# A new order of steps for five engines: attention and a mixture of experts in one kernel

## What was changed

The plan lists the same steps in another order, and with it go the bank pairs that the score units take and the products that use bank 6. The order was drawn up with a longer duration assumed for the coefficient products (CB), and with KO held to the first wait of GpSimd in which it stood, behind the first two transfers of the fourth stack filling (FI.3). No instruction changes; the functions of the five engines and the loads stay as they were. The diff of the plan is cut to its head and to its second batch half.

```diff
@@ PLAN_TEXT @@
-PJ.0.0 PJ.0.2 PJ.0.3 PJ.0.1 PH.0.1 PJ.0.4 PH.0.0 PL.0.0 FI.0.0 PJ.1.4 PL.0.1 FI.0.1 PJ.1.0 FI.0.2 PJ.1.1
-FI.1.0 FI.1.1 PJ.1.5 FI.1.2 PJ.0.6 PH.1.2 PH.1.0 PL.1.2 PJ.0.5 PL.1.0 PJ.0.7 PH.0.2 PL.0.2 PJ.1.2 PH.0.3
-PL.0.3 FI.2.0 S1.0.0 FI.2.1 S1.0.1 MX.0.0 S1.0.2 FI.2.2 PJ.1.3 ZS.0.0 MX.0.1 VP.1.0 PH.1.1 PL.1.1 S1.0.3
-ZS.0.1 S1.0.4 MX.0.2 VP.0.0 MX.0.3 VP.1.1 ZS.0.2 VP.0.1 VC.1.0 MX.0.4 S1.1.0 VC.0.0 S1.1.1 MX.1.0 NM.0.0
-VP.0.2 NH.0.0 NE.0.0 S1.1.2 NL.0.0 MX.1.1 S1.1.3 ND.0.0 VP.0.3 MX.1.2 VP.1.2 VC.0.1 MX.1.3 S1.1.4 S1.2.0
-VP.1.3 FI.3.0 MX.1.4 FI.3.1 KO.0.0 PJ.1.6 VC.1.1 MX.2.0 NM.1.0 S2.0.0 NH.1.0 S1.2.1 NE.1.0 EX.0.0 NL.1.0
-S2.0.1 MX.2.1 EX.0.1 S1.2.2 ND.1.0 MX.2.2 S2.0.2 PM.0.0 S1.2.3 EX.0.2 FI.3.2 MX.2.3 S1.2.4 S2.0.3 PJ.1.7
-EX.0.3 MX.2.4 S1.3.0 PH.1.3 PM.0.1 S2.0.4 MX.3.0 PM.0.2 NM.2.0 EX.0.4 S1.3.1 NH.2.0 PM.0.3 S2.1.0 MX.3.1
-S1.3.2 NE.2.0 EX.1.0 PL.1.3 S1.3.3 S2.1.1 NL.2.0 PV.0.0 LG.0.0 EX.1.1 MX.3.2 ND.2.0 FI.4.0 LG.0.1 MX.3.3
...
-HH.1.0 OT.7.0 HL.1.0 GG.4.1 ON.7.0 GP.3.1 SG.4.0 WL.0.5 OTR.1.0 GM.3.0 OTR.1.1 OA.1.0 DN.0.0 GA.4.0
-OA.1.1 CB.3.0 HH.2.0 DN.0.1 HM.3.0 HL.2.0 GG.5.0 HH.3.0 Y.1.0 Y.1.1 Y.1.2 YA.1.0 Y.1.3 YT.1.0 DN.1.0
-YA.1.1 RS.1.0 GP.4.0 YT.1.1 GP.4.1 DN.1.1 LN.1.0 RS.1.1 DN.2.0 HL.3.0 GM.4.0 GG.5.1 LN.1.1 CB.4.0 SG.5.0
-DN.2.1 HM.4.0 DN.3.0 HH.4.0 XT.1.0 HL.4.0 XT.1.1 XH.1.0 GP.5.0 XH.1.1 XL.1.0 DN.3.1 XL.1.1 DN.4.0 GA.5.0
-GG.6.0 RL.1.0 GG.6.1 LC.1.0 GG.7.0 SG.6.0 RT.1.0 GP.5.1 RK.1.0 GG.7.1 GP.6.0 GP.6.1 GM.5.0 TH.1.0 GG.8.0
-GM.6.0 SG.7.0 DN.4.1 RW.1.0 CB.5.0 GP.7.0 HM.5.0 GP.7.1 HH.5.0 GG.8.1 GM.7.0 HL.5.0 RC.1.0 SG.8.0 GG.9.0
-RD.1.0 GP.8.0 CB.6.0 DN.5.0 HM.6.0 GP.8.1 YS.0.0 GG.9.1 CB.7.0 SG.9.0 GG.10.0 GM.8.0 HH.6.0 GG.10.1
-HM.7.0 DN.5.1 HL.6.0 HH.7.0 CB.8.0 GP.9.0 SG.10.0 HL.7.0 GP.9.1 HM.8.0 GG.11.0 GM.9.0 DN.6.0 YS.0.1
-GP.10.0 GG.11.1 RZ.0.1 CB.9.0 SG.11.0 GP.10.1 RZ.0.0 HH.8.0 DN.6.1 GM.10.0 DN.7.0 HM.9.0 HL.8.0 HH.9.0
-GP.11.0 HL.9.0 GP.11.1 CB.10.0 DN.7.1 HM.10.0 DN.8.0 GM.11.0 HH.10.0 HL.10.0 DN.8.1 LZ.0.0 DN.9.0 DN.9.1
-DN.10.0 CB.11.0 DN.10.1 HM.11.0 YR.1.0 HH.11.0 HL.11.0 LZ.0.1 DN.11.0 DN.11.1 OU.0.1 YS.1.0 OU.0.0
-YS.1.1 RZ.1.0 LZ.1.0 RZ.1.1 LZ.1.1 OU.1.0 OU.1.1
+PJ.0.0 PJ.0.2 PJ.0.1 PJ.0.3 PH.0.0 PL.0.0 PJ.0.4 PH.0.1 PL.0.1 FI.0.0 PJ.0.6 FI.0.1 PJ.0.7 FI.0.2 FI.1.0
+PJ.1.0 PH.0.3 FI.1.1 PL.0.3 PJ.0.5 FI.1.2 PJ.1.1 PH.0.2 PL.0.2 FI.2.0 PJ.1.4 PH.1.0 FI.2.1 PL.1.0 S1.0.0
+FI.2.2 S1.0.1 ZS.0.0 MX.0.0 PJ.1.5 S1.0.2 MX.0.1 PH.1.2 S1.0.3 ZS.0.1 VP.0.0 PL.1.2 MX.0.2 VP.0.1 ZS.0.2
+VP.1.0 VC.0.0 MX.0.3 S1.0.4 S1.1.0 MX.0.4 VP.1.1 MX.1.0 NM.0.0 S1.1.1 NH.0.0 VC.1.0 NE.0.0 S1.1.2 NL.0.0
+S1.1.3 MX.1.1 PJ.1.2 ND.0.0 MX.1.2 VP.1.2 S1.1.4 MX.1.3 S1.2.0 VP.1.3 MX.1.4 PJ.1.3 VC.1.1 MX.2.0 NM.1.0
+S2.0.0 NH.1.0 S1.2.1 NE.1.0 EX.0.0 NL.1.0 S1.2.2 MX.2.1 PH.1.1 S2.0.1 ND.1.0 VP.0.2 EX.0.1 MX.2.2 VP.0.3
+PM.0.0 S2.0.2 PL.1.1 S1.2.3 EX.0.2 S2.0.3 MX.2.3 PJ.1.6 EX.0.3 S2.0.4 S1.2.4 VC.0.1 PM.0.1 S1.3.0 MX.2.4
+EX.0.4 PJ.1.7 FI.3.0 FI.3.1 KO.0.0 S2.1.0 MX.3.0 PM.0.2 PH.1.3 NM.2.0 S1.3.1 PM.0.3 EX.1.0 PL.1.3 S1.3.2
+FI.3.2 NH.2.0 S2.1.1 LG.0.0 PV.0.0 NL.2.0 NE.2.0 EX.1.1 MX.3.1 FI.4.0 FI.4.1 ND.2.0 MX.3.2 FI.4.2 ZS.0.3
...
+HM.2.0 HL.1.0 GP.3.1 GA.3.0 OT.7.0 WL.0.5 GG.4.0 ON.7.0 GG.4.1 GM.3.0 OTR.1.0 DN.0.0 OA.1.0 HH.2.0
+CB.3.0 OTR.1.1 HM.3.0 HL.2.0 DN.0.1 OA.1.1 SG.4.0 Y.1.0 HH.3.0 GA.4.0 Y.1.1 GP.4.0 YA.1.0 GP.4.1 YT.1.0
+Y.1.2 GM.4.0 RS.1.0 Y.1.3 DN.1.0 YA.1.1 GG.5.0 YT.1.1 CB.4.0 GG.5.1 LN.1.0 RS.1.1 GP.5.0 SG.5.0 HL.3.0
+DN.1.1 HM.4.0 GP.5.1 LN.1.1 HH.4.0 DN.2.0 HL.4.0 XT.1.0 XT.1.1 XH.1.0 DN.2.1 XH.1.1 XL.1.0 DN.3.0 XL.1.1
+DN.3.1 GA.5.0 RL.1.0 GG.6.0 LC.1.0 DN.4.0 RT.1.0 GG.6.1 RK.1.0 GP.6.0 SG.6.0 GG.7.0 GP.6.1 GM.5.0 TH.1.0
+GG.7.1 GM.6.0 CB.5.0 SG.7.0 GG.8.0 HM.5.0 GG.8.1 RW.1.0 GP.7.0 SG.8.0 GP.7.1 HH.5.0 RC.1.0 HL.5.0 GM.7.0
+DN.4.1 RD.1.0 GP.8.0 CB.6.0 GP.8.1 HM.6.0 DN.5.0 GM.8.0 GG.9.0 YS.0.0 GG.9.1 GP.9.0 SG.9.0 GP.9.1 HH.6.0
+RZ.0.0 GG.10.0 GM.9.0 GG.10.1 HL.6.0 CB.7.0 GP.10.0 HM.7.0 GG.11.0 LZ.0.0 HH.7.0 GP.10.1 SG.10.0 HL.7.0
+CB.8.0 DN.5.1 HM.8.0 DN.6.0 GM.10.0 HH.8.0 CB.9.0 DN.6.1 HM.9.0 GG.11.1 HL.8.0 DN.7.0 SG.11.0 HH.9.0
+CB.10.0 GP.11.0 HM.10.0 DN.7.1 HL.9.0 HH.10.0 DN.8.0 HL.10.0 YS.0.1 DN.8.1 GP.11.1 DN.9.0 GM.11.0 RZ.0.1
+DN.9.1 LZ.0.1 DN.10.0 CB.11.0 OU.0.1 DN.10.1 HM.11.0 OU.0.0 YR.1.0 HH.11.0 HL.11.0 DN.11.0 DN.11.1
+YS.1.0 YS.1.1 RZ.1.0 LZ.1.0 RZ.1.1 LZ.1.1 OU.1.0 OU.1.1
@@ UNIT_TEXT, ON_BANK_6 @@
-UNIT_TEXT = "01201201201201201201020120012012102102012012010210210120120120120120120101010101"
+UNIT_TEXT = "01201201201201202102102100210210212010210210210210120120120120102102102010101010"
...
-ON_BANK_6 = [('PJ', 1, 0), ('VP', 1, 0), ('VP', 0, 2), ('PJ', 1, 6), ('OTR', 1, 1), ('Y', 1, 2), ('XT', 1, 1)]
+ON_BANK_6 = [('PJ', 1, 4), ('VP', 1, 0), ('PJ', 1, 2), ('PJ', 1, 6), ('OTR', 1, 1), ('Y', 1, 2), ('XT', 1, 1)]
```

More of the change, by code:

```diff
@@ L65 @@
-VP.1.3 FI.3.0 MX.1.4 FI.3.1 KO.0.0 PJ.1.6 VC.1.1 MX.2.0 NM.1.0 S2.0.0 NH.1.0 S1.2.1 NE.1.0 EX.0.0 NL.1.0
-S2.0.1 MX.2.1 EX.0.1 S1.2.2 ND.1.0 MX.2.2 S2.0.2 PM.0.0 S1.2.3 EX.0.2 FI.3.2 MX.2.3 S1.2.4 S2.0.3 PJ.1.7
-EX.0.3 MX.2.4 S1.3.0 PH.1.3 PM.0.1 S2.0.4 MX.3.0 PM.0.2 NM.2.0 EX.0.4 S1.3.1 NH.2.0 PM.0.3 S2.1.0 MX.3.1
-S1.3.2 NE.2.0 EX.1.0 PL.1.3 S1.3.3 S2.1.1 NL.2.0 PV.0.0 LG.0.0 EX.1.1 MX.3.2 ND.2.0 FI.4.0 LG.0.1 MX.3.3
-FI.4.1 ZS.0.3 S2.1.2 OC.0.0 S1.3.4 EX.1.2 S2.1.3 MX.3.4 OT.0.0 EX.1.3 S1.4.0 PM.1.0 ON.0.0 S2.1.4 EX.1.4
@@ new lines @@
+S2.0.0 NH.1.0 S1.2.1 NE.1.0 EX.0.0 NL.1.0 S1.2.2 MX.2.1 PH.1.1 S2.0.1 ND.1.0 VP.0.2 EX.0.1 MX.2.2 VP.0.3
+PM.0.0 S2.0.2 PL.1.1 S1.2.3 EX.0.2 S2.0.3 MX.2.3 PJ.1.6 EX.0.3 S2.0.4 S1.2.4 VC.0.1 PM.0.1 S1.3.0 MX.2.4
+EX.0.4 PJ.1.7 FI.3.0 FI.3.1 KO.0.0 S2.1.0 MX.3.0 PM.0.2 PH.1.3 NM.2.0 S1.3.1 PM.0.3 EX.1.0 PL.1.3 S1.3.2
+FI.3.2 NH.2.0 S2.1.1 LG.0.0 PV.0.0 NL.2.0 NE.2.0 EX.1.1 MX.3.1 FI.4.0 FI.4.1 ND.2.0 MX.3.2 FI.4.2 ZS.0.3
+S2.1.2 OC.0.0 S1.3.3 EX.1.2 S2.1.3 MX.3.3 EX.1.3 S1.3.4 PM.1.0 S2.1.4 MX.3.4 FI.5.0 OT.0.0 EX.1.4 PM.1.1
@@ new lines @@
+S2.2.0 ON.0.0 PM.1.2 S2.2.1 EX.2.0 S1.4.0 PM.1.3 MX.4.0 NM.3.0 NH.3.0 S1.4.1 LG.0.1 EX.2.1 NE.3.0 FI.5.1
+NL.3.0 S1.4.2 MX.4.1 FI.5.2 GH.0.0 S2.2.2 ND.3.0 PV.1.0 GH.0.1 PM.2.0 EX.2.2 MX.4.2 LG.0.2 GH.0.2 S2.2.3
+OC.1.0 S1.4.3 EX.2.3 S2.2.4 MX.4.3 EX.2.4 PM.2.1 S1.4.4 S2.3.0 MX.4.4 PM.2.2 OT.1.0 EX.3.0 PM.2.3 S1.5.0
+S2.3.1 MX.5.0 S2.3.2 EX.3.1 PV.2.0 ON.1.0 EX.3.2 PM.3.0 LG.0.3 S1.5.1 OC.2.0 NM.4.0 MX.5.1 S2.3.3 NH.4.0
+S1.5.2 NE.4.0 EX.3.3 NL.4.0 S1.5.3 MX.5.2 S2.3.4 PM.3.1 ND.4.0 OT.2.0 EX.3.4 PM.3.2 MX.5.3 S1.5.4 GH.0.3
@@ new lines @@
+PM.3.3 GH.0.4 PV.3.0 ON.2.0 MX.5.4 NM.5.0 S1.6.0 NH.5.0 OC.3.0 NL.5.0 NE.5.0 S2.4.0 S2.4.1 MX.6.0 EX.4.0
+OT.3.0 ND.5.0 ON.3.0 S1.6.1 EX.4.1 S2.4.2 MX.6.1 OTR.0.0 GL.0.0 GH.0.5 S1.6.2 OA.0.0 GL.0.1 S1.6.3
+EX.4.2 MX.6.2 GL.0.2 OTR.0.1 PM.4.0 S2.4.3 OA.0.1 MX.6.3 S1.6.4 GL.0.3 GH.0.6 Y.0.0 GH.0.7 GL.0.4 GH.0.8
+MX.6.4 EX.4.3 Y.0.1 S2.4.4 PM.4.1 YA.0.0 S1.7.0 EX.4.4 PM.4.2 S2.5.0 YT.0.0 Y.0.2 EX.5.0 Y.0.3 MX.7.0
+RS.0.0 GH.0.9 S2.5.1 GH.0.10 PM.4.3 S1.7.1 YA.0.1 EX.5.1 S2.5.2 MX.7.1 NM.6.0 NH.6.0 S2.5.3 PM.5.0
@@ new lines @@
+EX.5.2 NE.6.0 PV.4.0 YT.0.1 EX.5.3 NL.6.0 RS.0.1 LN.0.0 ND.6.0 S2.5.4 OC.4.0 GL.0.5 S1.7.2 LN.0.1 EX.5.4
+OT.4.0 PM.5.1 GL.0.6 ON.4.0 GH.0.11 PM.5.2 MX.7.2 XT.0.0 GL.0.7 S1.7.3 XH.0.0 S2.6.0 PM.5.3 WH.0.0
+XL.0.0 S1.7.4 WH.0.1 GL.0.8 XT.0.1 GL.0.9 PV.5.0 XH.0.1 WL.0.0 EX.6.0 XL.0.1 GL.0.10 MX.7.3 GL.0.11
+RL.0.0 OC.5.0 MX.7.4 WH.0.2 S2.6.1 LC.0.0 S2.6.2 EX.6.1 RT.0.0 GG.0.0 RK.0.0 EX.6.2 PM.6.0 GG.0.1 S2.6.3
+SG.0.0 S2.6.4 GP.0.0 WH.0.3 GA.0.0 TH.0.0 NM.7.0 GP.0.1 NH.7.0 EX.6.3 NL.7.0 NE.7.0 GG.1.0 GM.0.0 GG.1.1
@@ new lines @@
+PM.6.1 RW.0.0 ND.7.0 GP.1.0 WL.0.1 SG.1.0 GP.1.1 EX.6.4 GA.1.0 WL.0.2 RC.0.0 PM.6.2 WH.0.4 GG.2.0 RD.0.0
+PM.6.3 GG.2.1 OT.5.0 SG.2.0 S2.7.0 ON.5.0 S2.7.1 EX.7.0 PV.6.0 GA.2.0 EX.7.1 GM.1.0 PM.7.0 S2.7.2 OC.6.0
+S2.7.3 GG.3.0 EX.7.2 OT.6.0 EX.7.3 S2.7.4 ON.6.0 GG.3.1 EX.7.4 PM.7.1 CB.0.0 PM.7.2 GP.2.0 HM.0.0 SG.3.0
+PM.7.3 GP.2.1 HH.0.0 CB.1.0 HL.0.0 PV.7.0 HM.1.0 GM.2.0 HH.1.0 WL.0.3 WH.0.5 WL.0.4 CB.2.0 OC.7.0 GP.3.0
+HM.2.0 HL.1.0 GP.3.1 GA.3.0 OT.7.0 WL.0.5 GG.4.0 ON.7.0 GG.4.1 GM.3.0 OTR.1.0 DN.0.0 OA.1.0 HH.2.0
```

## The computation

```python
def attn(x, Wq, Wk, Wv, Wp):                       # B, S, D = 2, 512, 256; H = 16, hd = 16
    q = (x @ Wq.T).reshape(B, S, H, hd).transpose(0, 2, 1, 3)      # k and v alike
    scores = jnp.einsum('bhqd,bhkd->bhqk', q, k) / jnp.sqrt(hd)
    attn = jax.nn.softmax(jnp.where(causal, -jnp.inf, scores), axis=-1)
    out = jnp.einsum('bhqk,bhkd->bhqd', attn, v).transpose(0, 2, 1, 3).reshape(B, S, D)
    return out @ Wp.T
def ffn(x, router_w, gate_w, up_w, down_w):         # E = 8 experts of I = 96, K = 2
    probs = jax.nn.softmax(x @ router_w.T, axis=-1)
    w, sel = jax.lax.top_k(probs, 2)
    w = w / jnp.sum(w, axis=-1, keepdims=True)
    coeff = jnp.sum(jax.nn.one_hot(sel, E) * w[..., None], axis=1)
    g, u = jnp.einsum('th,eih->eti', x, gate_w), jnp.einsum('th,eih->eti', x, up_w)
    y = jnp.einsum('eti,ehi->eth', jax.nn.silu(g) * u, down_w)
    return jnp.einsum('eth,te->th', y, coeff)
x = layernorm(x + attn(x, Wq, Wk, Wv, Wp))
x = layernorm(x + ffn(x, router_w, gate_w, up_w, down_w))
```

## Where the time went without the edit

| | |
|---|---|
| time, median of 3 executions | 174.15 us (174.03 to 176.66) |
| time of the profiled execution | 174.29 us |
| its span in the profile | 172.5 us |
| mean granted clock of TensorE | 0.996 |
| TensorE, matmul | 157.6 us busy (91%), 1187 instructions |
| TensorE, weight load | 107.2 us (62%) |
| VectorE | 119.8 us (69%), 246 instructions |
| ScalarE | 79.0 us (46%), 124 instructions |
| GpSimd | 79.2 us (46%), 122 instructions |
| chain that ended last | TensorE 83%, VectorE 7%, ScalarE 3%, DMA 3%, issue 1% |

### One profiled run, no edit

The page is one execution under the profiler, slowest core; times in us unless marked ns, Lnnn a source line. Parts: engine busy times, 40 slices in busy tenths (PEclk is TensorE's granted clock), DMA queues, the critical chain, the costliest instruction groups (busy, mean ns, idle before and its releaser), DMA issues.

```text
span 172.5 us, 3161 instructions
## 1 busy us (share of the span) xinstructions
PE 157.6 (91%) x1187; PEld 107.2 (62%) x1187; DVE 119.8 (69%) x246; ACT 79.0 (46%) x124; POOL 79.2 (46%) x122
## 2 busy tenths in 40 slices
PE   6699999888989989999889999999999699999950
PEld 2243677455645455675546766489997488889950
DVE  6624989799695967869876752543963656968484
ACT  2025131476777876984557868254041512522100
POOL 6844980899694721595831553643350002020011
PEclk9999999999999999999999999999999999999998
DMA  4999640304729500000000000000000000000033
GB/s 92 358 417 388 239 150 8 123 5 88 281 114 305 198 7 9 1 4 0 4 4 0 4 0 0 4 0 0 4 2 0 0 0 0 4 0 0 0 122 122
DMA packets 4765, 13.17 MB, mean 76 GB/s; under 512 B 784, under 2 KB 1040, under 8 KB 4752
## 3 DMA queue, kind: packets, MB, share of 16 engines
q0 software_dynamic: 2144, 7.87, 13.4%
q1 hardware_dynamic: 2176, 4.33, 7.0%
q10 hardware_dynamic: 432, 0.79, 1.4%
HBM read 5.51 MB, written 1.05 MB: 38 GB/s over the span
## 4 chain that ended last, share of the span: by engine, by line
PE 83%; DVE 7%; ACT 3%; DMA 3%; issue 1%; DVEq 0%
PE unit L864 17%; PE bank L790 11%; PE unit L894 10%; PE unit L742 7%; PE unit L774 7%; PE bank L724 4%; PE bank L815 4%; PE bank L711 4%; PE unit L711 4%; DMA early<-wqk_dram 3%; PE unit L753 3%; PE bank L799 2%; DVE mx L567 2%; PE bank L864 2%; PE bank L875 2%; PE bank L805 1%
## 5 line engine op out<-in xcount | busy, mean ns | idle before, releaser
L567 DVE TENSOR_REDUCE mx<-unit 128x2 f32<-128x1024 f32 (+3 forms) x56 | 48.7, 911 | 8.4 <-PE unit L753 8.2
L864 PE MATMUL unit<-stack,qk 128*128 128x512 f32 x126 | 34.3, 401 | 1.6 <-DVE early L647 1.4
L449 ACT ACTIVATE pt<-unit 128x1024 f32<-128x1024 f32 x32 | 32.0, 1025 | 6.1 <-PE unit L774 6.1
L363 POOL TENSOR_SCALAR_AFFINE_SELECT pt<-pt 128x512 f32<-128x512 f32 x32 | 20.6, 660 | 23.3 <-ACT pt L449 23.1
L864 PEld LDWEIGHTS unit<-stack,qk 128*128 128x128 f32 x126 | 22.4, 188 | 7.0 <-issue 2.5
L742 PE MATMUL unit<-stack 64*128 64x512 f32 (+3 forms) x128 | 18.9, 357 | 2.1 <-ACT pt L449 0.9
L790 PE MATMUL bank<-pt,vv 128*32 128x512 f32 (+3 forms) x256 | 18.9, 436 | 0.0
L356 POOL TENSOR_TENSOR rstd<-var_eps,minus_half 128x2 f32<-128x2 f32 x8 | 5.7, 720 | 28.7 <-DVE var_eps L532 28.7
L774 PE MATMUL unit<-stack 64*128 64x512 f32 (+3 forms) x128 | 18.4, 359 | 0.5 <-ACT pt L452 0.5
L297 POOL DMA_DIRECT2D stack<-qk x18 | 12.0, 735 | 10.5 <-ACT qk L429 5.6
L894 PE MATMUL unit<-stack 128*128 128x256 f32 x120 | 16.4, 285 | 0.0
(11 more groups left out here) (111 smaller groups left out, 235.7 us busy)
## 6 DMA issues: line engine op xcount, KB each, us to landing
stack<-qk POOLq DMA_DIRECT2D x12, 256.0 KB, 4.2
stack<-qk POOLq DMA_DIRECT2D x6, 512.0 KB, 4.7
early<-wgu_dram POOLq DMA_DIRECT2D x4, 384.0 KB, 4.8
x<-x_dram SPq DMA_DIRECT2D x2, 512.0 KB, 7.9
out_dram<-x SPq DMA_DIRECT2D x4, 256.0 KB, 2.2
wd_raw<-wd_dram SPq DMA_DIRECT2D x1, 768.0 KB, 9.6
early<-wqk_dram ACTq DMA_DIRECT2D x2, 256.0 KB, 5.9
early<-xT_dram SPq DMA_DIRECT2D x1, 512.0 KB, 7.7
```

The costliest lines, as they stand in the source:

```text
L363: nc.gpsimd.affine_select(out=v, in_=v, compare_op=ALU.is_ge, fill=0.0, base=0, pattern=[[0, QH], [1, P]], channel_multiplier=-1).then_inc ...
L449: nc.scalar.activation(p[:, :, u % 2, PT_AT[u]:PT_AT[u] + 512], scores[:, :, :], ACT.Exp, scale=SCALE).then_inc(done["EX"], 1)
L567: last = nc.vector.tensor_reduce(to, src, axis=AX.X, op=ALU.max)
L864: last = nc.tensor.matmul(dst[:, :], w[:, k, col:col + P], x1T[:, part, b, k, :], start=(k == 0 and w is gu_lo), stop=(k == KC - 1 and w i ...
```

## Expected

The prediction took the kernel to be bound by TensorE, busy 157.6 of 172.5 us. Its sum was 174.15 + 1.3 - 1.7 + 0.7 - 0.4, about 174.1 us, with 172.0 to 176.2 us holding it 8 times in 10.

## Measured

The kernel now needs 9.2% more time.

The changed kernel takes 191.37 us (median of 5 executions, 190.58 to 192.36) and the kernel before 174.36 us (5 executions); the ratio is 1.092, with a 95% interval of 1.086 to 1.099. The executions of the kernel before fall on two levels, 174.0 to 174.4 us and 175.7 to 176.7 us, so that its median is 174.36 us here and 176.0 us beside the experiments. The profiled execution took 192.36 us, with a span of 190.6 us.

The account below looks back on a forecast made before the run.

Parts of the forecast that it names:

- it only reorders, so what it can win is TensorE's idle time: Whole kernel: no engine's work changes, so only TensorE's idle time between first projection and last down product can be won.
- the wait for the first scores: Before the first scores: eleven projection products instead of thirteen, TensorE there at about 15.6 us, new wait of about 1.3 us.
- the waits of the attention stage: Attention stage: two products kept back and finer mixing of unit turns fill 1.7 us of 4.2 us of waits.
- the wait of the second router: Second router stage: one product fewer covers the multiplication behind the ranking, so TensorE's wait grows by 0.7 us.
- The one rival with a time of its own: Scores start 1.5 us sooner, attention stage loses half its idle time: 170.5 us; chance of over 2% faster 0.04.
- the second router's own +0.3 us: Second router stage: 0.7 us more wait, less 0.4 us given back by a better-filled rest of the stage.
- the slower side: Whole kernel: outcome slower by over 2%, given a chance of 0.05.
- At full clock throughout: Whole kernel: TensorE, busy 157.6 of 172.5 us, runs at full clock all the way.
- The 0.4 us that the stage was to give back: Second router stage, behind its wait: a better-filled rest may win back 0.4 us.

## Looking back

### Why the prediction was wrong

The forecast was 174.1 us, no difference to speak of, and the kernel took 191.4 us, 9.2% more. The main cause of the loss is one step of GpSimd: its constants, about 7.2 us of small operations, were moved from ahead of the first causal cut to behind the second. The first product with v, which needs all four cuts of its group, then kept TensorE waiting for 6.2 us, and the clock fell to half behind that wait. With the constants alone moved back ahead of the cuts the changed kernel took 178.6 us, so they account for 12.8 of the 17.0 us. With the constants alone made late in the old kernel, it took 184.1 us beside 176.0 us.

**The step that failed: "it only reorders, so what it can win is TensorE's idle time".** This asks only what can be won. The prediction followed TensorE's own order through the new plan and priced three places in it: the wait for the first scores, the waits of the attention stage and the wait of the second router. Its sum has no term for GpSimd, at 46% busy, whose constants had changed their place; they cost 12.8 us. The words just ahead of the constants are the same two transfers as before, but the first two cuts had moved ahead of those transfers. All it took was one row and one addition. The constants run 31.04 to 38.20 us in the kernel before, 7.2 us without a gap, and the last cut of the group ends at about 41.3 us, 1.5 us ahead of the start of the product that needs it (42.73 us). The same 7.2 us put between those cuts do not fit into 1.5 us; the difference, 5.7 us, is close to what was measured, a product that started 5.4 us later (48.12 us). That TensorE is busy for 157.6 us bounds the time from below; it says nothing of how much a reordering can lose. The one rival with a time of its own lay on the faster side, at 170.5 us, and left out the second router's own +0.3 us, with which it comes to 170.9 us, less than 2% faster. On the slower side, where the outcome lay, the prediction gave a chance but no mechanism.

**The clock was taken as given.** "At full clock throughout" was right for the kernel before and was then used as a constant. Behind the 6.2 us of idle time TensorE ran at 0.50, which is 1.2 GHz, until about 52 us: the product with v took 4.28 us instead of 2.29 us. When 52 small products filled the wait, with nothing else changed, the clock stayed at 1.00 and the kernel took 184.95 instead of 191.37 us. Of the 12.8 us that the constants cost, 6.4 us were thus slower work and what came of it (191.37 less 184.95), and 6.3 us the delay itself (184.95 less 178.61). The split is rough: the executions with the wait filled range from 183.9 to 186.6 us, and the kernel with the early constants lost about 1.0 us to slow first products, which would be added to the delay. The Trainium skill, "TensorE: Matmul & The Clock Gate", section "HAM oscillation — how this bites in real kernels", describes the same pattern, a wait for data long enough to bring the clock to half, so that the next burst of products starts slow; this case's trace agrees, with 0.50 to 0.51 granted from 46 to 52 us.

**The wait for the first scores: right in kind, too large in size.** The prediction had eleven projection products ahead of the first scores instead of thirteen, and a wait of about 1.3 us for the stack's transfer. The wait was 0.7 us, and the scores started at 16.6 us where they had started at 17.3 us. In the kernel with the filled wait, whose order is the same up to there, it was 1.1 us.

**The gain in the attention stage, put at 1.7 us, did not come.** With the constants out of the way, the transposes behind the first norm started at 86.2 us, against 84.7 us in the kernel before. Of these 1.5 us, 0.3 us were there at the first scores (17.66 against 17.33 us), behind projection products that began slowly in that trace (the first four 1.06 us each in the median, instead of 0.59 us). From there to the transposes TensorE was idle for 4.1 us, against 3.7 us in the kernel before, so nothing of the 1.7 us came. From 30 to 42 us TensorE did work for 11.7 us where it had done 10.6 us, but from 42 to 66 us only 21.4 us where it had done 22.7 us. So the early waits were filled and later ones took their place; that it was the products kept back that filled them was not tried.

**The second router's wait: right.** It was forecast to grow from 1.4 us by one product, 0.7 us; it measured 2.1 us. The 0.4 us that the stage was to give back did not come: from the ranking's transposes to the last residual products it took 30.1 us in the kernel with early constants, against 28.7 us before, 1.4 us more where 0.3 us were forecast. With the steps behind the last scores in their old order it took 28.7 us again.

**A wait not foreseen, 1.5 us for the first batch half's coefficients.** It remained in both kernels with early constants. There VectorE's small steps for the coefficients coincide with GpSimd's splitting of weights and, before and behind it, with causal cuts. Of the kernel with early constants, first GpSimd, then VectorE:

```profile
98.54 1.45 POOL L375 TENSOR_TENSOR stack<-wd_raw,stack 128x256 fp32r<-128x256 f32 x2
```

```profile
98.70 0.63 DVE L625 TENSOR_TENSOR c<-is_best,wsel 128x32 f32<-128x32 f32 x1
99.25 0.78 DVE L625 TENSOR_TENSOR coef<-is_best,wsel 128x32 f32<-128x32 f32 x1
```

The same two took 0.19 us each in the kernel before, where GpSimd was idle at the time. The whole chain of small steps took 3.4 us (98.07 to 101.42) instead of 1.9 us (96.24 to 98.14). The overlap is seen; no run took it apart, so that it is the cause is not shown. The Trainium skill, "SBUF — State Buffer", section "Who interferes with whom", says that a VectorE instruction with two inputs in SBUF contends with a GpSimd instruction that reads SBUF. The rows agree with that: both multiplications above read two SBUF tensors, GpSimd's subtraction reads SBUF too, and they took 0.63 and 0.78 us for 0.19 us.

**What stays open.** Against the kernel before on the same chip, the early constants leave 1.7% (0.9 to 2.5%). About 1 us of it lies behind the last scores: with the steps there in their old order the kernel took 177.1 us, and the spans were 175.9 and 176.9 us. The rest lies ahead of them, in waits of 1.5 and 0.6 us and in the attention stage; which reordered words make it was not tried. What makes the first projection products slow in some executions is open too, and so is whether it sets the two levels of the kernel before.

### What to carry to other kernels

When a plan for several in-order engines is drawn up anew, follow every engine's queue through it, not only the busiest one's: take each block without a gap (here 7.2 us of constants) and compare it with the slack of what now stands behind it (here 1.5 us). Long work that is needed late belongs where its engine waits anyway, and "the same place in the list" is no place, since its neighbours move. Price a long wait of TensorE with the slower clock behind it: here the two were of like size, about 6 us each. And before two traces are compared, look at a part that the change does not reach: here the first products differed by 2 us between kernels.

### What the runs showed of the hardware that was not expected

- The clock's loss outlived its cause. Filling one wait of 6.2 us gained 6.4 us, of which the first product with v accounts for 1.9 us; two later stretches at half clock were gone from its trace.
- The first four projection products took 1.06 us each in the median in three traces (the kernel with early constants, the same with the old order behind the last scores, and the kernel before with late constants) and 0.59 us in the other three, with the granted clock given as 1.00 in all six. The first 14 took 8.2 to 8.3 us instead of 6.3 us, or the first ten 6.9 us instead of 4.6 us.
- A wait of about 2.1 us for the same operand, in the second router, stood in three kernels. In the changed kernel the clock fell to 0.59 and 0.56 right behind it (154 to 158 us); in the one with the wait filled and the one with early constants it stayed full. The length of the wait alone did not decide it, and what did was not tried.
- VectorE operations on 128 x 32 elements took 0.63 and 0.78 us beside GpSimd's work and 0.19 us without it. In the changed kernel two normalizing operations on 128 x 256 elements took 2.38 us together while GpSimd subtracted 128 x 512 elements (141.16 to 143.78 us); the median of one is 0.41 us.
